# Layer 1's attention scores on two halves of the TensorE array, with loads and small vector work moved to other engines

**Profile.** The page is one execution under the profiler, slowest core; times in us unless marked ns, Lnnn a source line. Parts: engine busy times, 40 slices in busy tenths (PEclk is TensorE's granted clock), DMA queues, the critical chain, the costliest instruction groups (busy, mean ns, idle before and its releaser), DMA issues.

```text
span 324.8 us, 7467 instructions
## 1 busy us (share of the span) xinstructions
PE 292.7 (90%) x2576; PEld 230.1 (71%) x2576; DVE 210.2 (65%) x715; ACT 134.5 (41%) x315; POOL 102.5 (32%) x231
## 2 busy tenths in 40 slices
PE   3489476999689999999998999999999999999985
PEld 2365254896487787767875788878869787687784
DVE  6665926668748887889797867774676473553130
ACT  2141132424333345654454544554354345635621
POOL 2250030536714347304462235235432230021010
PEclk9999997599979999999999999999999999999999
DMA  7997799827530056033033030002003002100000
GB/s 232 224 174 151 205 228 207 186 65 203 118 96 0 3 135 155 19 85 78 1 91 88 23 88 6 4 18 55 26 0 93 21 0 55 41 17 8 16 18 16
DMA packets 33464, 26.38 MB, mean 81 GB/s; under 512 B 23428, under 2 KB 29668, under 8 KB 33332
## 3 DMA queue, kind: packets, MB, share of 16 engines
q1 hardware_dynamic: 31428, 23.12, 29.7%
q10 hardware_dynamic: 2000, 2.79, 2.9%
HBM read 19.51 MB, written 6.36 MB: 80 GB/s over the span
## 4 chain that ended last, share of the span: by engine, by line
PE 83%; DMA 8%; DVE 3%; issue 2%; POOL 1%; ACT 1%; SPq 1%; DVEq 0%; POOLq 0%
PE ps_work L1809 16%; PE ps_work L1949 14%; PE ps_pv L1906 9%; PE ps_work L1989 9%; PE ps_near L1858 5%; PE ps_far L1882 5%; DMA kq<-mxA_dram 3%; PE ps_near L1915 3%; PE ps_work L1838 3%; PE ps_far L1886 3%; DMA mxA_dram<-mtA 2%; PE ps_near L1809 2%; PE ps_near L1865 2%; DMA x_all<-in_x_dram 2%; PE ps_work L1796 2%; PE ps_work L1832 2%
## 5 line engine op out<-in xcount | busy, mean ns | idle before, releaser
L862 ACT ACTIVATE pt<-ps_far 128x512 f32<-128x512 f32 x96 | 55.6, 599 | 54.3 <-PE ps_far L1886 27.6
L1268 DVE TENSOR_REDUCE nmaxN<-ps_near 128x4 f32<-128x512 f32 x64 | 42.8, 684 | 16.1 <-PE ps_near L1858 15.7
L1906 PE MATMUL ps_pv<-pt,va 128*32 128x128 f32 x768 | 35.8, 286 | 0.0
L1264 DVE CUSTOM_DVE_ANT_0 ps_near<-ps_near,maskq 128x128 f32<-128x128 f32 x128 | 32.9, 325 | 4.2 <-PE ps_near L1865 4.2
L669 POOL TENSOR_TENSOR suhid<-suhid,wb 128x256 f32<-128x256 f32 x24 | 19.8, 834 | 38.0 <-DVE suhid L1386 20.1
L1989 PE MATMUL ps_work<-xht,upw 128*128 128x128 f32 x256 | 31.3, 277 | 0.5 <-ACT xht L871 0.5
L1989 PEld LDWEIGHTS ps_work<-xht,upw 128*128 128x128 f32 x256 | 29.8, 192 | 1.4 <-ACT xht L871 0.9
L1809 PE MATMUL ps_work<-dnw,ups_sb 128*128 128x256 f32 x128 | 29.2, 381 | 1.7 <-issue 1.7
L1949 PE MATMUL ps_work<-xht,wg_sb 128*128 128x128 f32 x192 | 28.0, 292 | 0.0
L1906 PEld LDWEIGHTS ps_pv<-pt,va 128*32 128x32 f32 x768 | 17.1, 110 | 14.9 <-issue 11.2
L702 POOL TENSOR_SCALAR_AFFINE_SELECT pt<-pt 128x512 f32<-128x512 f32 x32 | 20.0, 637 | 24.2 <-ACT pt L862 24.1
(11 more groups left out here) (146 smaller groups left out, 509.3 us busy)
## 6 DMA issues: line engine op xcount, KB each, us to landing
kq<-kq_dram SPq DMA_DIRECT2D x32, 128.0 KB, 3.5
kq_dram<-kqp SPq DMA_DIRECT2D x24, 128.0 KB, 2.7
qt<-xq_dram SPq DMA_DIRECT2D x48, 64.0 KB, 2.2
kq<-kq_dram SPq DMA_DIRECT2D x32, 64.0 KB, 2.9
xq_dram<-xqp SPq DMA_DIRECT2D x24, 64.0 KB, 1.7
upq_sb<-in_upq_dram SPq DMA_DIRECT2D x1, 1024.0 KB, 5.3
ups_sb<-in_ups_dram SPq DMA_DIRECT2D x4, 256.0 KB, 4.5
dns_sb<-in_dns_dram SPq DMA_DIRECT2D x2, 512.0 KB, 7.6
```

What stands on the lines that cost most here:

```text
L862: a.activation(pt_of(key, r)[:], heads(far.bank(key, r)[:], P), ACT.Exp, scale=float(HD0 if s == "A" else HD1) ** -0.5).then_inc(exp_ready, 1)
L1264: last = v.tensor_tensor_reduce(out=src[:, j * P:(j + 1) * P], in0=src[:, j * P:(j + 1) * P], in1=maskq[:], op0=ALU.add, op1=ALU.max, scal ...
L1268: v.tensor_reduce(dst, src, AX_X, ALU.max, negate=True).then_inc(near.done(key, r), 1)
L1906: last = m.matmul(pv.bank(use, r)[j * PVW:(j + 1) * PVW, (k % 4) * P:(k % 4 + 1) * P], value, pt_of(key, r)[:, j, :], start=True, stop=Tru ...
```

**Starting point.**

| | before |
|---|---|
| time, median of 3 runs | 327.88 us (325.22 to 330.37) |
| profiled execution: its time / its span | 326.71 us / 324.8 us |
| TensorE matmuls busy / weight loads busy | 292.7 us (90%) / 230.1 us (71%) |
| VectorE busy | 210.2 us (65%) |
| ScalarE busy | 134.5 us (41%) |
| GpSimd busy | 102.5 us (32%) |
| mean granted clock of TensorE | 0.974 |

**Task.**

```python
x = x + L0_xattn(layernorm(x), ctx)   # 16 heads of 16, causal, Wq, Wkv, Wout
x = x + L0_ffn(layernorm(x))          # 8 experts of 96, top 2, silu(gate) * up
x = x + L1_xattn(layernorm(x), ctx)   # 32 query heads over 8 key heads of 8, no weights
x = x + L1_ffn(layernorm(x))          # 256 -> 1024 -> 256, 4-bit weights + low rank

def L1_xattn(q, k, v):                # k = v = ctx
    qh = q.reshape(B, S, 8, 4, 8).transpose(0, 2, 3, 1, 4)
    kh = k.reshape(B, S, 8, 8).transpose(0, 2, 1, 3)
    scores = einsum('bkgsd,bktd->bkgst', qh, kh) / sqrt(8)
    return einsum('bkgst,bktd->bkgsd', softmax(scores), vh)
```

**Patch.**

- The key tile of layer 1 becomes kb1: one key head's 48 terms on partitions 0 to 47, the other's on 64 to 111, without zeros. natural_n and shifted_b issue for each pair one product on the lower and one on the upper 64 rows of the array, into the two banks of the ring, and wait for both banks. The loads of queries, maxima and context follow this layout.
- Loads of rows, context, scales and weights go from SyncE's queue to ScalarE's; the rows come in four groups (row 0, row 1, rows 2-3, rows 4-7) instead of two.
- normalise(), low_p(), low_n(), the constants of set_up() and value_ones(), and the sums of dequantised and low-rank weights move from VectorE to GpSimd; copy_maxima() moves from VectorE to ScalarE.
- Two keep_busy() calls (two 128x512 products each, into an unused bank) are put into TensorE's order. The order tables of the rings and the order of the calls on every engine are new.

```diff
+GROUP_OF = (0, 1, 2, 2, 3, 3, 3, 3)
...
-        kz1 = sb("kz1", [P, 2, KV1 // 2, ROWS, P], BF16)
+        kb1 = sb("kb1", [P, KV1 // 2, ROWS, P], BF16)
...
-            def queries_in(r, s):
-                sp.wait_ge(xq_out[QUERY_PART[s]], 16 * (r + 1))
+            def queries_in(r, part, half):
+                sp.wait_ge(xq_out[part], 16 * (r + 1))
...
+                first, n = QUERY_PART.index(part), QUERY_PART.count(part)
+                to = qt1[r % 2][half * HALF + first * HD1:half * HALF + (first + n) * HD1].rearrange("p h t -> p (h t)")
+                sp.dma_start(to, xq_dram[r, part, half].rearrange("(o d h) t -> o d (h t)", o=1, d=HD1).broadcast_to(
+                    [n, HD1, NH1 // 2 * P])).then_inc(xq_in[r % 2], 16)
...
+            def low_n(r):
+                pool.wait_ge(xq_mid, r + 1)
+                wait_past(pool, xq_out[2], 16 * r)
+                g.tensor_tensor(xqp[:, 2], heads(xqres[:], P), xqp[:, 1], ALU.subtract).then_inc(xq_low, 1)
+            def normalise(s, r, src, ring, key):
+                pool.wait_ge(ln_rstd[s], r + 1)
+                if r > 0:
+                    wait_full(pool, ring, key, r - 1)
+                g.tensor_scalar(xhat[s][:], src, mv[s][:, 0:1], rstd[s][:], ALU.subtract, ALU.mult).then_inc(xhat_ready[s], 1)
+            def low_rank_added(r, w, s, n):
...
+                    g.tensor_tensor(w, w, s, ALU.add).then_inc(ready, 1)
...
+            def rows_in(r, n):
+                first, last = GROUP_OF.index(n), GROUP_OF.index(n) + GROUP_OF.count(n)
+                act.dma_start(x_all[:, first:last, :], x[first:last].rearrange("r p d -> p r d")).then_inc(x_in[n], 16)
+                act.dma_start(ct_all[:, first:last, :], ctxt[first:last].rearrange("r p t -> p r t")).then_inc(ct_in[n], 16)
...
-                v.tensor_scalar(xhat[s][:], src, mv[s][:, 0:1], rstd[s][:], ALU.subtract, ALU.mult).then_inc(xhat_ready[s], 1)
...
-                v.tensor_copy(mt[to][:], near.bank(key, r)[0:n, 0:2 * P].bitcast(BF16)).then_inc(near.done(key, r), 1)
+                a.activation(mt[to][:], near.bank(key, r)[0:n, 0:2 * P].bitcast(BF16), ACT.Copy).then_inc(near.done(key, r), 1)
...
+            def keep_busy(r, n):
+                key = ("W", n)
+                pe.wait_ge(spare_ready, 1)
+                wait_free(pe, pv, key, 0)
+                for _ in range(2):
+                    last = m.matmul(pv.bank(key, 0)[:], spare[:, 0:P], spare[:], start=True, stop=True)
+                last.then_inc(pv.done(key, 0), 1)
...
-                    for jj in range(2):
-                        j = 2 * (k % 2) + jj
-                        last = m.matmul(to[:, jj * 2 * P:(jj + 1) * 2 * P], qt1[r % 2][0:rows, 4 * u + j, :], kz1[0:rows, :, u, r, :],
-                                        start=True, stop=True)
+            def natural_n(r, u):
+                keys = [("N", "nat", 2 * u + half) for half in range(2)]
+                for key in keys:
+                    wait_free(pe, near, key, r)
...
+                for j in range(4):
+                    for half in range(2):
+                        terms = slice(half * HALF, half * HALF + TERMS * HD1)
+                        last = m.matmul(near.bank(keys[half], r)[:, j * P:(j + 1) * P], qt1[r % 2][terms, 4 * u + j, :], kb1[terms, u, r, :],
+                                        start=True, stop=True)
+                last.then_inc(near.full, 2)
...
-                    u, half, rows = k // 2, k % 2, 2 * TERMS * HD1 + 4
-                    last = m.matmul(to[:], kz1[0:rows, half, u, r, :], qt1[r % 2][0:rows, 4 * u:4 * u + 4, :], start=True, stop=True)
+            def shifted_b(r, u):
+                wait_past(pe, exp_ready, far.at(("B", 2 * u + 1), r) - 1)
...
+                for half in range(2):
+                    terms = slice(half * HALF, half * HALF + TERMS * HD1 + 2)
+                    last = m.matmul(far.bank(("B", 2 * u + half), r)[:], kb1[terms, u, r, :], qt1[r % 2][terms, 4 * u:4 * u + 4, :], start=True,
+                                    stop=True)
+                last.then_inc(far.full, 2)
```

More of the change, by code:

```diff
@@ L569, in _ @@
             maxima_out("A", 7)
             maxima_in("A", 7)
+            queries_out(4, 0)
+            queries_out(4, 1)
+            queries_out(4, 2)
+            queries_in(4, 2, 0)
+            queries_in(4, 1, 1)
+            queries_in(4, 2, 1)
+            queries_in(4, 0, 1)
+            queries_in(4, 1, 0)
+            maxima_out("B", 3)
+            queries_in(4, 0, 0)
+            maxima_in("B", 3)
             store(0)
+            queries_out(5, 0)
+            maxima_out("B", 4)
@@ L607, in _ @@
+            queries_in(6, 2, 0)
+            queries_in(6, 1, 1)
+            maxima_out("B", 6)
+            maxima_in("B", 6)
+            queries_out(7, 0)
+            store(1)
+            queries_in(7, 0, 0)
+            queries_out(7, 2)
+            queries_in(7, 0, 1)
+            queries_out(7, 1)
+            queries_in(7, 2, 1)
+            queries_in(7, 2, 0)
+            queries_in(7, 1, 1)
+            queries_in(7, 1, 0)
+            store(2)
+            maxima_out("B", 7)
             store(3)
-            maxima_out("B", 7)
+            store(4)
@@ new lines, in set_up, with value_ones @@
+            def set_up(r):
+                for tensor in [mexp["P"], mexp["N"], wexp]:
+                    g.memset(tensor[:], 0.0).then_inc(zeroed_ready, 1)
+                g.memset(minus_one[:], -1.0).then_inc(zeroed_ready, 1)
+                for tensor in va1:
+                    g.memset(tensor[:], 1.0).then_inc(zeroed_ready, 1)
+                for e in range(E):
+                    g.memset(expert[:, e:e + 1], float(e)).then_inc(zeroed_ready, 1)
+            def value_ones(r):
+                for tensor in va0:
+                    g.memset(tensor[:], 1.0).then_inc(va0_ones, 1)
@@ L738, in _ @@
+            layernorm_rstd("A", 1)
+            normalise_a(1)
+            hidden_weighed(0, 1)
+            layernorm_rstd("P", 7)
+            hidden_weighed(0, 2)
+            low_p(5)
+            normalise_p(7)
+            causal(3, 0)
+            causal(3, 1)
+            causal(3, 2)
             layernorm_rstd("M", 0)
+            normalise_m(0)
+            causal(3, 3)
             router_weights(1)
-            layernorm_rstd("P", 6)
+            low_n(0)
+            layernorm_rstd("A", 2)
@@ L755, in _ @@
+            layernorm_rstd("M", 1)
+            normalise_m(1)
+            causal(4, 1)
+            layernorm_rstd("A", 3)
+            values(0)
+            causal(4, 2)
+            causal(4, 3)
             hidden_weighed(2, 0)
             hidden_weighed(2, 1)
+            normalise_a(3)
             hidden_weighed(2, 2)
-            layernorm_rstd("A", 3)
-            causal(4, 1)
-            causal(4, 2)
-            layernorm_rstd("M", 2)
-            causal(4, 3)
+            values(1)
@@ L763, in _ @@
+            low_n(1)
+            low_rank_added(0, upw, ups_sb, 0)
+            low_p(7)
+            causal(5, 0)
+            low_rank_added(0, upw, ups_sb, 1)
+            causal(5, 1)
+            layernorm_rstd("A", 4)
+            layernorm_rstd("M", 2)
+            causal(5, 2)
+            normalise_a(4)
+            causal(5, 3)
+            normalise_m(2)
+            low_rank_added(0, upw, ups_sb, 2)
             router_weights(3)
-            layernorm_rstd("A", 4)
+            low_rank_added(0, dnw, dns_sb, 0)
@@ L765, in _ @@
+            low_n(2)
             hidden_weighed(3, 0)
+            values(2)
+            low_rank_added(0, upw, ups_sb, 3)
             hidden_weighed(3, 1)
+            causal(6, 0)
+            causal(6, 1)
             hidden_weighed(3, 2)
+            causal(6, 2)
+            causal(6, 3)
+            router_weights(4)
+            low_rank_added(0, dnw, dns_sb, 1)
+            layernorm_rstd("M", 3)
+            normalise_m(3)
             layernorm_rstd("B", 0)
-            layernorm_rstd("M", 3)
@@ L793, in _ @@
-            hidden_weighed(5, 2)
-            layernorm_rstd("B", 2)
-            layernorm_rstd("A", 6)
-            layernorm_rstd("M", 5)
-            router_weights(6)
             causal(7, 0)
             causal(7, 1)
+            hidden_weighed(5, 1)
             causal(7, 2)
+            hidden_weighed(5, 2)
+            causal(7, 3)
+            layernorm_rstd("B", 2)
+            layernorm_rstd("M", 5)
+            values(4)
+            normalise_m(5)
+            layernorm_rstd("A", 6)
@@ L817, in _ @@
             layernorm_rstd("B", 4)
+            hidden_weighed(7, 1)
+            normalise_b(4)
+            hidden_weighed(7, 2)
             layernorm_rstd("M", 7)
+            normalise_m(7)
+            low_n(7)
             layernorm_rstd("B", 5)
-            values(7)
+            normalise_b(5)
             with_bias(5)
@@ L823, in _ @@
             with_bias(6)
+            values(7)
+            normalise_b(6)
             layernorm_rstd("B", 7)
```

(422 more changed lines are left out.)

1504 lines of the change are left out of this document (550 added, 954 removed), and 126 rows, old and new, of tables (FAR, NEAR, PV, WORK).

**Predicted.** The prediction took TensorE, busy 90% of the span, to set the pace: 327.9 - 20.6 (paired halves) - 7 (start) + 4 (GpSimd and banks) = 304.3, say 304 us, between 294 and 319.

**After the run.** Run time went up by 11.3%.

The changed kernel takes 367.89 us in the median (362.49 to 371.47) against 327.88 us: it is slower, with a ratio of 1.113 (95% interval 1.097 to 1.130), so 37 us by the ratio. Ratios here are taken over undisturbed runs on the same chip (of the changed kernel 362.49 and 365.46 us) and need not be the quotient of the two medians. The profiled execution took 362.49 us, its span is 360.7 us.

What follows compares the result with a forecast made beforehand.

Steps and rivals of the forecast that it cites:

- 20.6 for pairs on TensorE: Layer 1's scores on TensorE: paired row halves save 11.6 us on shifted scores and 9.0 on maxima, together 20.6 us.
- 7 at the start: TensorE's early waits, 9.9 us for normalised rows and 7.6 for maxima by DMA: about 7 of 17.5 us return.
- 4 for GpSimd and the waits for both banks: Cost charged: 4 us for slower normalisations on GpSimd, some 0.3 us per chain, and pairs needing both banks free at once.
- Against that: The prediction's list of costs: GpSimd's longer normalisations and pairs needing both banks free at once, charged at 4 us.
- The strongest way to the other side: Layer 1's halves run one after the other, the start gains nothing, GpSimd's latency shows: about 337 us; slower had chance 0.06.
- the halves run side by side: Layer 1's score products on upper and lower 64 rows overlap in TensorE's array, as column groups do; gain 20.6 us.

**Why the prediction was wrong.**

The prediction was 304 us, as 327.9 less 20.6 for pairs on TensorE, less 7 at the start, plus 4 for GpSimd and the waits for both banks. Measured: 367.89 us against 327.88.

**The main cause is the loads of layer 1's queries, which the prediction did not mention.** It took the change for one of engines and left out of its sum that these loads, which bring a row's queries back from DRAM, were rewritten: from six of 16 partitions for each row to six whose source has the number of copies, 3, 2 or 1, as its outermost dimension. A transfer of 3 or 2 copies is carried by few of the 16 DMA engines (for 24 transfers 128 arrivals on their semaphore, where there had been 384; while queries landed 0.17 of the DMA engines were busy in one such wait, 2.7 of 16, where it had been 0.51, or 8.2). TensorE waited 18.1 us for queries, in seven waits, where it had not waited at all, and during or just after five of them its clock fell to 1.2 GHz. With these loads alone mended, in twelve transfers of eight partitions for each row and the same bytes, the changed kernel took 339.65 us (ratio 1.040 instead of 1.113): 24 us of the 37 that were lost by the ratios. In a kernel with the halves but the old order and the old division of the engines, putting these loads in took it from 348.41 to 374.82 us. The step that failed is the list of costs, "Against that": it had GpSimd's latency and the banks, and the rewritten loads stood at nothing without a reason. The strongest way to the other side, halves one after the other at 337 us, had no loads in it either. The last load used to land 0.6 to 3.7 us before the product that needs it; by that little slack a load that lands 2.5 us later (4.8 instead of 2.3 us after the last issue, in the mean) is on the path in nearly every row.

**That the halves run side by side was right; the 20.6 us were mis-sized.** The groups' busy times fell by 20.3 us, almost as predicted, and TensorE's time did not. The step that failed here is to take a group's busy time for what it costs TensorE: it counts each product from start to end, and the ends overlap the next products' starts. By steps from start to start a wide product of the maxima takes 111 to 113 ns and a pair of halves 56, and a pair of shifted scores 223 ns against twice 220: 128 x 55 ns and 32 x 217 ns are 14 us. From that goes the price of changing between products on the whole array and on halves, about 95 ns more from start to start each way, measured with the halves put into the kernel before in its own order, and 75 times in the changed kernel: 7 us. And 0.8 us go to the two keep_busy() calls. What is left, about 6 us as an estimate, is near what TensorE's busy time shows once the loads are mended: 288.0 us, 4.7 less than before, with 17 us at half clock in both.

**The 7 us at the start did not come.** The wait for the first normalised rows fell from 9.9 to 6.5 us and that for maxima that come back by DMA from 7.6 to 4.8, but new ones stand in their place (5.2 us for a bank of layer 0's maxima, 3.8 for its keys and queries, 2.7 for exponents), and by 80 us TensorE had been busy 53.2 us, where it had been busy 58.5. With the loads mended it was 53.6, and with the normalisations and third parts back on VectorE as well 58.2 (one profiled execution each), which points to the work moved to GpSimd for this delay. Taking a sum off a wait holds only if nothing else ends at the same time.

**The 4 us for GpSimd and banks were probably too few.** A normalisation of 128x256 takes 1.24 us on GpSimd, not 0.8, against 0.43 to 0.53 on VectorE, and the third part of the queries 0.67 against 0.41; the latter also stood behind other work there for up to 4.4 us, where on VectorE it had been 1.3 at most. With normalisations and third parts back on VectorE the changed kernel took 354.79 us, 10 us less by the ratios; with the loads mended as well, 336.79, about 4 us less than with the loads alone, which is not clear of the noise. What the waits for both banks cost in the new order is not settled: with the banks filled in turn and the loads mended it took 339.28 us in the median against 339.65, but its runs spread from 333.27 to 342.79. In the old order, pairs that wait for both banks took 348.41 us and single halves 339.13.

Open: about 9 us remain (ratio 1.028) with loads, normalisations and third parts mended. Twice the transfers explain perhaps 2 to 4 of them (the kernel before with its loads split in two took 330.04 us, ratio 1.013, interval 1.001 to 1.025). The rest is mostly waiting: TensorE's idle time was 42.7 us in the profiled execution, at 340.0 us the longest of the four, against 32.1 in the kernel before. Its cause lies in what was not tried alone: the loads on ScalarE's queue, the sums and constants on GpSimd, the maxima's copies on ScalarE, the waits for both banks, and the new order.

**What to carry to other kernels.**

When a diff rewrites a transfer, compare the outermost dimension of its two sides before and after, and look in the trace for how long before its consumer it lands; a dimension of 2 or 3 copies put outermost made the transfers narrow here, though the bytes were the same. Size a gain on TensorE by the steps from one product's start to the next, not by a group's busy time, and count how often the order goes from whole array to part of it and back. A gain on the busiest engine is only had if what feeds it keeps up: an idle stretch costs its length and, where the granted clock falls, part of the stretch behind it.

**What the runs showed of the hardware.**

- Products on a half of the rows next to products on the whole array cost about 95 ns more at each change (112 to 207 ns into the halves, 220 to 317 ns out of them). Next to products on column groups they cost nothing more than products on all rows did (205 ns into them, either way).
- The loads of a row's queries with 3, 2 or 1 copies outermost had landed 3.9 to 6.6 us after the last of them was issued, those of 16 partitions after 2.1 to 3.2 us. In the median the next issue followed a load of 3 copies after 0.81 us, one of 2 copies after 0.73, one of 16 partitions after 0.46, and in the run with twelve loads of eight partitions after 0.34.
- During or just after five of the seven waits for queries the granted clock fell to 1.2 GHz, for 3.4 or 6.8 us. At half clock the matmuls of the experts, 112 ns from start to start, took 213.
- Two products on the two halves start 3 ns apart. With one half's four products issued first and the other's after them, the trace still shows them in turn, 13 ns apart, at about 56 ns for a pair.
